# The attention loop written out, with the small attention two chains ahead and the expert routing between the last rounds

## What was changed

- The loop becomes one written-out list of steps, ORDER, made by `sequence()` from three kinds of round (with 2, 1 or 0 chains of B) and a PLAN. The first two rounds hold two chains of B, the next twelve one, the last two none.
- EXTRA places layer norm (N2S, N2N), transposes (ZT), gate (GL), ranks (RK) and scatter (SC) into rounds 14 and 15.
- QB and KB have two buffers; the copies of wq, wk and of A's values into wA and VA are gone, since addresses are constants. The deviation of this layer norm is taken by Ln and Exp instead of Sqrt.
- Experts: GpSimd copies the tile's 128x512 first weights, TensorE makes the hidden layer transposed by four matmuls, ScalarE's gelu writes it where the output matmuls read it; the four transposes and VectorE's copy per tile are gone. The expert weights are loaded into storage of their own once the last chain of B is added.

```diff
-STEPS = [
-    ("SA", 2, 1), ("SA", 1, 1), ("SA", 3, 0), ("SA", 3, 1), ("SA", 0, 0), ("SA", 2, 0), ("SA", 1, 0), ("SA", 0, 1),
...
+ROUND = {
+    2: [
...
+    1: [
+        ("QBs", 0), ("qA",), ("mB", 0), ("kA",), ("L", 0), ("PA", 2, 0), ("SB", 1, 0, 0), ("SB", 2, 0, 0), ("L", 1),
+        ("PA", 0, 0), ("r",), ("SB", 3, 0, 0), ("cw",), ("PA", 1, 1), ("SB", 0, 0, 0), ("TOT",), ("PA", 2, 1),
+        ("ct",), ("cf",), ("PA", 1, 0), ("VB", 0, 0), ("cfh",), ("SB", 2, 1, 0), ("SB", 0, 1, 0), ("cfl",),
+        ("PA", 0, 1), ("SB", 3, 1, 0), ("BC", 0, 0), ("SB", 1, 1, 0), ("BC", 1, 0), ("oA", 0), ("BC", 1, 1),
+        ("BC", 3, 1), ("VB", 1, 0), ("BC", 0, 1), ("BC", 3, 0), ("VA", 0, 0), ("PA", 3, 0), ("oB", 0), ("BC", 2, 0),
+        ("VA", 0, 1), ("BC", 2, 1), ("PB", 3, 0, 0), ("rB", 0), ("PA", 3, 1), ("VA", 1, 0), ("oA", 1), ("VA", 1, 1),
+        ("PB", 1, 1, 0), ("PB", 1, 0, 0), ("PB", 2, 1, 0), ("mA",), ("yA",), ("SA", 0, 0), ("PB", 3, 1, 0),
+        ("SA", 2, 0), ("SA", 3, 1), ("PB", 0, 1, 0), ("SA", 1, 1), ("sB", 0), ("SA", 0, 1), ("PB", 0, 0, 0),
+        ("SA", 1, 0), ("SA", 2, 1), ("SA", 3, 0), ("PB", 2, 0, 0), ("yB", 0)],
...
+PLAN = (2, 2, 1, 1, 1, 1, 1, 1, 1, 1, 1, 1, 1, 1, 0, 0)
+EXTRA = {14: [(2, ("N2S",)), (6, ("N2N", 0)), (8, ("N2N", 1)), (10, ("N2N", 2)), (12, ("N2N", 3)), (14, ("ZT", 0)), (18, ("ZT", 1)), (20, ("ZT", 2)), (22, ("ZT", 3)), (30, ("GL",)), (36, ("RK",)), (38, ("SC", 0))],
+         15: [(3, ("SC", 1)), (12, ("SC", 2)), (14, ("SC", 3))]}
...
-            with pe.Fori(0, ITERS - 1) as it:
-                steps(STEPS, it, Ring("body", it))
-            steps(EPI_STEPS, ITERS - 1, Ring("epilogue", ITERS - 1))
...
+            for key, c in ORDER:
+                kind = key[0]
...
-            def hidden(i, u, which):
+            def hidden(i, u):
 
-                pe.wait_ge(s_zs, i * 4 + (u + 1))
+                pe.wait_ge(s_w1s, i * 4 + (u + 1))
                 pe.wait_ge(s_hr, i * 4 + (u + 1))
-                t.matmul(ps[:, 2 + u % 2, :], zs[:, u % 2, :], w1e[:, bass.ds(which, 1), :].rearrange("p e f -> p (e f)"),
-                         start=True, stop=True).then_inc(s_hf, 1)
-
-            def hidden_transposed(i, u):
-                pe.wait_ge(s_hc, i * 4 + (u + 1))
-                pe.wait_ge(s_hr, i * 4 + (u + 3))
                 for f in range(FB):
-                    mm = t.transpose(ps[:, 4 + u % 2, f * P:(f + 1) * P], he[:, u % 2, f * P:(f + 1) * P], ident)
-                mm.then_inc(s_ht, 1)
+                    mm = t.matmul(ps[:, 2 + u % 2, f * P:(f + 1) * P],
+                                  w1s[:, u % 2, f * P:(f + 1) * P],
+                                  zsT[:, bass.ds(i * 4 + u, 1), :].rearrange("p s t -> p (s t)"), start=True, stop=True)
+                mm.then_inc(s_hf, 1)
...
-                    g.tensor_copy(zs[:, u, :], zsT[:, bass.ds(i * 2 + u, 1), :].rearrange("p s t -> p (s t)")).then_inc(s_zs, 1)
...
+                    g.tensor_copy(w1s[:, u % 2, :], w1e[:, bass.ds(which[u], 1), :].rearrange("p e f -> p (e f)")).then_inc(s_w1s, 1)
```

More of the change, by code:

```diff
@@ L1 @@
+from collections import Counter
 from contextlib import ExitStack
@@ L25 @@
 HDB = 8
-ITERS = BATCH * GROUPS
 EXPERTS, FF = 8, 512
@@ new lines @@
+ROUND = {
[31 rows of a table added]
+AHEAD = {
[15 rows of a table added]
+PLAN = (2, 2, 1, 1, 1, 1, 1, 1, 1, 1, 1, 1, 1, 1, 0, 0)
+EXTRA = {14: [(2, ("N2S",)), (6, ("N2N", 0)), (8, ("N2N", 1)), (10, ("N2N", 2)), (12, ("N2N", 3)), (14, ("ZT", 0)), (18, ("ZT", 1)), (20, ("ZT", 2)), (22, ("ZT", 3)), (30, ("GL",)), (36, ("RK",)), (38, ("SC", 0))],
+         15: [(3, ("SC", 1)), (12, ("SC", 2)), (14, ("SC", 3))]}
+A_CHAINS = GROUPS * BATCH
+B_CHAINS = GROUPS * BATCH
+SMALL = ("PB", "mB", "QBs", "SB", "VB", "oB", "rB", "sB", "yB")
+JH = [(j, h) for h in range(2) for j in range(HG)]
@@ new lines, with before @@
+AFTER = {"PA": [("qA",), ("kA",)], "mA": [("PA", j, h) for j, h in JH], "SA": [("mA",)], "r": [("L", 1)], "cw": [("r",)],
+         "TOT": [("cw",)], "ct": [("TOT",)], "cf": [("ct",)], "cfh": [("cf",)], "cfl": [("cfh",)], "BC": [("cfl",)],
+         "yA": [("oA", 0), ("oA", 1)], "mB": [("PB", j, h) for j, h in JH], "QBs": [("mB",)], "SB": [("QBs",)],
+         "oB": [("VB", 1)], "rB": [("oB",)], "sB": [("rB",)], "yB": [("sB",)]}
+def before(key):
+    if key[0] == "L":
+        return [("SA", j, key[1]) for j in range(HG)]
+    if key[0] == "VB":
+        return [("SB", j, key[1]) for j in range(HG)]
+    if key[0] == "VA":
+        return [("BC", 2 * key[1] + n, key[2]) for n in range(2)]
+    if key[0] == "oA":
+        return [("VA", key[1], 1)]
+    return AFTER.get(key[0], [])
@@ new lines, in sequence, with target, name, run @@
+def sequence():
+    done, seq = Counter(), []
+    starts = [sum(PLAN[:r]) for r in range(len(PLAN) + 1)]
+    def target(use, r, early):
+        small = use[0] in SMALL
+        if r + early >= len(PLAN):
+            return -1
+        if not small:
+            return r + early
+        return starts[r + early] + use[-1] if use[-1] < PLAN[r + early] else -1
+    def name(use):
+        return use[:-1] if use[0] in SMALL else use
+    def run(key, chain, rest):
+        while done[key] <= chain:
+            c = done[key]
+            for k in before(key):
+                if done[k] <= c and rest.get(k, -1) < c:
+                    run(k, c, rest)
+            if done[key] == c:
+                seq.append((key, c))
+                done[key] += 1
+    rounds = [(ROUND[PLAN[0]], AHEAD[PLAN[0]], -1)] + [(ROUND[n], AHEAD[n], r) for r, n in enumerate(PLAN)]
+    for uses, ahead, r in rounds:
+        marks = []
+        for i, use in enumerate(uses):
+            early = 1 if use in ahead else 0
+            marks.append((name(use), -1 if r + early < 0 else target(use, r, early)))
+        for i, (key, chain) in enumerate(marks):
+            seq += [(u, 0) for place, u in EXTRA.get(r, ()) if place == i]
+            rest = {}
+            for k, c in marks[i + 1:]:
+                rest[k] = max(rest.get(k, -1), c)
+            run(key, chain, rest)
+    return seq
@@ new lines @@
+ORDER = sequence()
+FILLS = ("SA", "PB", "BC", "SB", "qA", "kA", "PA", "ZT", "GL", "RK")
+COUNTED = ("SA", "SB", "PA", "PB", "BC")
+TILES = [u for u in ORDER if u[0][0] in FILLS]
+PLACE = {u: n for n, u in enumerate(TILES)}
+SLOTS = 3
+COUNT, FIRST, seen = {}, set(), Counter()
+for (_key, _chain) in ORDER:
+    if _key[0] in COUNTED:
+        seen[_key[0]] += 1
+        COUNT[_key, _chain] = seen[_key[0]]
+        if seen[_key[0]] % 8 == 1:
+            FIRST.add((_key, _chain))
+BANK_USES = {6: [("L", 0), ("TOT",), ("VA", 0, 0), ("VA", 1, 0), ("yA",)], 7: [("mA",), ("mB",), ("VB", 0), ("yB",)]}
@@ L160, in build, with all_of @@
+BANK_BEFORE = {}
+for _uses in BANK_USES.values():
+    _mine = [u for u in ORDER if u[0] in _uses]
+    BANK_BEFORE.update(zip(_mine[1:], _mine))
+LAST_SB = {_chain: _key for _key, _chain in ORDER if _key[0] == "SB"}
+assert all(c == COUNT[k, c] // 8 - (COUNT[k, c] % 8 == 0) for k, c in COUNT)
+def all_of(kind, pick, chain):
+    return max(COUNT[k, c] for k, c in COUNT if k[0] == kind and c == chain and pick(k))
 def build(nc, x, w_q, w_k, w_v, w_o, w_kgen, b_kgen, w_conv, b_conv, ln1_w, ln1_b, w_qkv, w_proj,
@@ L288, in build @@
         s_stg = [sem(f"projection_stored{n}") for n in range(2)]
-        s_qkB = sem("rows_loaded")
+        s_qkB = [sem(f"rows_loaded{n}") for n in range(2)]
         s_maxA = sem("maxA_taken")
@@ L377, in build @@
         yg = hT[:].rearrange("p (n d) -> p n d", d=D)
+        route = sb("route", [P, 80])
+        cmp = sb("cmp", [P, 480])
         slot = sb("slot", [P, NT], mybir.dt.int32)
         expert_of = sb("expert_of", [P, SLOT_TILES], mybir.dt.int32)
-        tot, tiles, upto, first, slot_f = (oB[:, 16 * n:16 * n + 16] for n in range(5))
-        cmp = rB
+        tot, tiles, upto, first, slot_f = (route[:, 16 * n:16 * n + 16] for n in range(5))
         hot = sb("hot", [P, EXPERTS, NT])
@@ L437, in _ @@
                 for r in range(3):
-                    sp.dma_start(rows[r][:, b * SEQ:(b + 1) * SEQ], stg[:, n % 2, parts[k][r], :].bitcast(F32)).then_inc(s_stg[n % 2], 16)
-            def spread_sums(it):
-                sp.wait_ge(s_oB, it + 2)
+                    sp.dma_start(rows[r][:, b * SEQ:(b + 1) * SEQ], stg[:, n % 2, parts[k][r], :]).then_inc(s_stg[n % 2], 16)
+            for c in range(B_CHAINS):
+                sp.wait_ge(s_oB, c + 1)
                 for j in range(HG):
                     sp.dma_start(rB[32 * j:32 * j + HDB, :], oB[32 * j + HDB:32 * j + 2 * HDB, :]).then_inc(s_lb, 16)
[L445 to L449, removed]
+            sp.wait_ge(s_acB, B_CHAINS)
             for e in range(0, EXPERTS, 4):
@@ L481, in _ @@
             pool.wait_ge(s_cst, 16)
-            g.tensor_copy(QB[:], col(7).broadcast_to([P, SEQ])).then_inc(s_pset, 1)
+            for n in range(2):
```

(216 more changed lines are left out.)

716 lines of the change are left out of this document (290 added, 426 removed), and 42 rows, old and new, of tables (AHEAD, ROUND, STEPS).

## What the kernel has to compute

```python
h = _dynamic_conv(hidden_states, ...)
scores = jnp.einsum('bhqd,bhckd->bhcqk', q, kc) * scale          # A
w = jax.nn.softmax(scores.astype(jnp.float32), axis=-1)
chunk_out = jnp.einsum('bhcqk,bhckd->bhcqd', w, vc)
sum_w = w.sum(axis=-1, keepdims=True)
out = (chunk_out * sum_w).sum(axis=2) / (sum_w.sum(axis=2) + 1e-09)
...
attn = softmax(einsum('bhnd,bhmd->bhnm', q, k) / sqrt(8))        # B
y = einsum('bhnm,bhmd->bhnd', attn, v) ... @ w_proj
...
logits = xf @ gate_w + gate_b                                    # experts
one_hot = jax.nn.one_hot(jnp.argmax(logits, axis=-1), E)
h = jax.nn.gelu(jnp.einsum('td,edh->teh', xf, w1), approximate=True)
y = jnp.einsum('teh,ehd->ted', h, w2)
out = jnp.einsum('te,ted->td', one_hot, y)
```

## The kernel as it stood

| what | value |
|---|---|
| time, median of 3 (lowest, highest) | 1071.46 us (1071.25, 1072.4) |
| profiled execution: its own time, its span | 1077.26 us, 1075.5 us |
| granted TensorE clock, mean | 0.92 |
| busy: PE, DVE, ACT, POOL | 871.6, 685.1, 465.6, 196.5 us |
| instructions: PE, DVE, ACT, POOL | 5686, 901, 622, 333 |
| DMA queues of instructions | 17 packets, 0.20 MB |
| share of the chain that ended last: PE, DVE, ACT, issue, DMA | 59%, 13%, 9%, 7%, 5% |

### One profiled run, no edit

How to read it: one execution, slowest core, us unless ns; L and a number is a source line. 1 busy time by engine, 2 the same in 40 slices (tenths; PEclk the granted TensorE clock), 3 DMA queues, 4 the chain that set the end, 5 groups by cost and what they waited for, 6 DMA issues and landing times.

```text
span 1075.5 us, 16258 instructions
## 1 busy us (share of the span) xinstructions
PE 871.6 (81%) x5686; PEld 427.7 (40%) x5687; DVE 685.1 (64%) x901; ACT 465.6 (43%) x622; POOL 196.5 (18%) x333
## 2 busy tenths in 40 slices
PE   2779999899998999999899998999985068807883
PEld 2434434244342434424244342433425045605552
DVE  5675776868668686776968769696644013323775
ACT  3327355463645537355463644627442022204451
POOL 5100220201102020220202202010100611050344
PEclk9789999999999999999999999999996579967996
DMA  7150000000000000000000000000004120010000
GB/s 203 66 183 1 18 17 0 17 0 17 8 9 17 0 17 0 17 17 0 17 0 17 14 3 17 0 17 0 17 4 156 39 64 25 20 49 1 10 10 20
DMA packets 29239, 29.79 MB, mean 28 GB/s; under 512 B 6404, under 2 KB 19207, under 8 KB 29223
## 3 DMA queue, kind: packets, MB, share of 16 engines
q1 hardware_dynamic: 19510, 18.62, 5.6%
q0 software_dynamic: 7696, 10.04, 3.6%
q10 hardware_dynamic: 2016, 0.93, 0.3%
HBM read 16.99 MB, written 11.53 MB: 27 GB/s over the span
## 4 chain that ended last, share of the span: by engine, by line
PE 59%; DVE 13%; ACT 9%; issue 7%; DMA 5%; SPq 4%; POOL 3%; DVEq 0%; ACTq 0%; POOLq 0%; PEldq 0%
PE ps L924 6%; PE ps L904 6%; DVE eA L1240 3%; PE ps L990 3%; DMA rB<-oB 3%; PE ps L936 3%; PE ps L883 3%; SPq L443 3%; PE ps L959 3%; PE ps L887 3%; PE ps L889 3%; PE ps L885 3%; DVE maxB L1231 3%; PE ps L1043 3%; PE ps L896 2%
## 5 line engine op out<-in xcount | busy, mean ns | idle before, releaser
L1235 DVE TENSOR_REDUCE maxA<-ps 128x16 bf16<-128x1024 f32 x128 | 153.4, 1219 | 27.1 <-PE ps L972 27.1
L1240 DVE TENSOR_TENSOR eA<-eA,ps 128x1024 f32<-128x1024 f32 x128 | 150.0, 1215 | 9.0 <-PE ps L947 9.0
L1231 DVE TENSOR_REDUCE maxB<-ps 128x2 bf16<-128x1024 f32 x128 | 149.0, 1221 | 0.2 <-PE ps L896 0.2
L673 ACT ACTIVATE eA<-ps 128x1024 f32<-128x1024 f32 x128 | 120.0, 1024 | 44.0 <-PE ps L889 44.0
L936 PE MATMUL ps<-eA,VA 128*32 128x512 f32 x1024 | 122.9, 598 | 11.1 <-ACT oA L695 11.1
L677 ACT ACTIVATE eB<-ps 128x1024 f32<-128x1024 f32 x128 | 123.8, 1023 | 1.3 <-PE ps L955 0.7
L1247 DVE TENSOR_TENSOR QBs<-QB,ps 128x512 fp32r<-128x512 f32 x16 | 11.0, 687 | 119.7 <-PE ps L862 119.7
L529 POOL TENSOR_TENSOR cr<-cr,cw 128x512 f32<-128x512 f32 x16 | 20.3, 1270 | 354.6 <-DVE cw L1244 354.6
L883 PE MATMUL ps<-QH,KH 64*128 64x512 f32 x256 | 74.3, 573 | 3.2 <-DVE maxB L1231 3.2
L924 PE MATMUL ps<-eB,VB 128*32 128x512 f32 x512 | 71.9, 687 | 0.1
L947 PE MATMUL ps<-cfl,spread 64*128 64x512 f32 x256 | 54.7, 466 | 15.0 <-ACT eB L677 7.7
(11 more groups left out here) (215 smaller groups left out, 1374.3 us busy)
## 6 DMA issues: line engine op xcount, KB each, us to landing
q_rows<-stg SPq DMA_DIRECT2D x12, 256.0 KB, 2.3
k_rows<-stg SPq DMA_DIRECT2D x12, 256.0 KB, 2.3
QB<-q_rows POOLq DMA_DIRECT2D x64, 48.0 KB, 2.0
KB<-k_rows POOLq DMA_DIRECT2D x64, 48.0 KB, 2.1
eA<-in_L_ffn_w_dram SPq DMA_DIRECT2D x2, 1024.0 KB, 7.9
by_expert<-cw POOLq DMA_DIRECT2D x1, 1536.0 KB, 8.4
v_all<-by_expert SPq DMA_DIRECT2D x3, 512.0 KB, 5.4
expert_out<-eB SPq DMA_DIRECT2D x6, 256.0 KB, 2.3
```

What stands on the lines that cost most here:

```text
L673: s.activation(eA[:, 2 * pair:2 * pair + 2, 2 * h + j % 2, :], t, ACT.Exp, scale=SCALE_A).then_inc(s_eA, 1)
L1231: v.tensor_reduce(top[:, h, :, 0:1], t, AX_X, ALU.max).then_inc(s_maxB, 1)
L1235: v.tensor_reduce(top[:, :, NCH * h:NCH * h + NCH], t.rearrange("p i (c k) -> p i c k", c=NCH), AX_X, ALU.max).then_inc(s_maxA, 1)
L1240: v.tensor_tensor(e, e, t, ALU.mult).then_inc(s_wts, 1)
```

## On the chip

New time over old: 0.9723, so faster.

| | before | after |
|---|---|---|
| time, median (lowest to highest) | 1071.47 us (1071.25 to 1072.4, 4 runs) | 1042.59 us (1037.73 to 1045.16, 4 runs) |
| ratio, 95% interval | | 0.9723 [0.9688, 0.9759] |
| profiled execution, span | 1077.26, 1075.5 us | 1045.16, 1043.4 us |
| start to the last sum of the attention outputs | 811.6 us | 844.1 us |
| from there to the first hidden matmul | 61.8 us | 6.9 us |

What follows compares the result with a forecast made beforehand. The prediction took the kernel as a chain of serial stages, with no engine filling a round. Loop, gap behind it and expert loop gave 1071 - 50 - 52 - 9 = 960 us, range 925 to 1000.

Steps and rivals of the forecast that it cites:

- longer lead-in: Start of the attention loop, with the small attention two chains ahead: costs some 12 us.
- Bound of the round: Plain attention round: spread stands beside another chain's work, 45.2 us becomes about 41.5; twelve rounds save 45 us.
- First two rounds against last two: Attention loop: a second small chain in each of the first two rounds, none in the last two, cancels roughly.
- Layer norm and routing in the free time of the last rounds: Last attention rounds: they fit mostly into free VectorE time, 20 us less than a full drain round took.
- Gap behind the loop: Last small-attention sum to first hidden matmul: 62.5 us, of which about 10 stay; 52 less.
- Expert loop: Expert loop of 24 tiles, 70.9 us: transposes leave, back edge stays, GpSimd copies more; 8 to 10 us less.
- Instructions fetched as they run: Slower case, chance 0.05: sixteen written-out rounds each pause 8 us for instructions, 128 us lost, about 1088 us.

## Looking back

### Why the prediction fell short

The direction was right, the time was 82.6 us off, and nearly all of that is the attention loop. It was forecast to end 50 us earlier; in the profiled executions it ended 32.5 us later (844.1 against 811.6). The two other terms came out: 54.9 us less between the loop and the expert loop (52 forecast), 8.4 us less in the expert loop (9 forecast). The loop's terms against the trace, from one output of the large attention to another:

| stretch | forecast | before | after | difference |
|---|---|---|---|---|
| start to the third output: longer lead-in, two rounds with a second small chain | +12, second chains set against the last two rounds | 215.8 us | 248.3 us | +32.5 |
| third to fourteenth: eleven of the twelve plain rounds | -45 for twelve | 504.8 us | 497.9 us | -6.9 |
| fourteenth to sixteenth: no small chain, layer norm and routing put in | -20 | 87.4 us | 95.2 us | +7.8 |

The forecast terms add up to -53, which was put at 50; neither the 12 nor the 20 was read from a row. The first line is good to a few us only, since the first output came at 132.3 to 138.6 us in the four kernels that are alike up to there.

The gain of 29 us has two sources. The larger is the rest of the change: with the new expert loop alone in the old kernel the time fell by 15 us, and with the loop written out as well, but no lead, by 18 to 21. The smaller is what the change is built around: the two-chain lead and the routing between the last rounds together are worth 10 us (1052.25 without, 1042.59 with), since hiding the routing gave 34.6 us and the lead it needs cost 25.0 (1077.22 us with the lead and the routing behind the loop).

- **Bound of the round (wrong, 45 us).** I wrote that a plain round (one chain of each attention) would fall from 45.2 to about 41.5 us, as the spread of the small attention's sums would stand beside work of another chain. Eleven plain rounds of the changed kernel average 45.25 us, 44.76 at full clock, the same as with the loop written out in the old order of steps (44.77). The step that failed: from "another chain's work stands beside it" I concluded that nothing waits. But ScalarE works in order, and its wait for the spread DMA still stood ahead of a copy of the large attention that TensorE needs. With that one step moved behind the copy, a round at full clock took 43.20 us and the kernel 1029.74 us, 12.9 less. The Trainium skill, "DMA: Bandwidth & Descriptors", section Rules for kernel authors, advises to issue a DMA early and to wait late on its semaphore; the trace agrees, with 1.56 us less per round. The rest of the 3.7 us that I took off the round was shown by no row, and what holds the round at 43.20 us is open.
- **First two rounds against last two (wrong).** I wrote that a second small chain in the first two rounds and none in the last two cancel roughly. The first two took 62.4 and 61.5 us, 16 to 17 more than a plain round each, though the second small chain added at most 12.5 to 13.8 us of busy time to any engine (TensorE, modelled). In the first of them the chain of waits stays on VectorE for 16.0 us in a row, with row maxima of both attentions and the weights of the large one in turn, and it passes through a spread by DMA again. The last two gave back 11 us in all: with the lead and the routing behind the loop, the last two steps from output to output were 48.7 and 28.6 us, against 44.7 and 43.5 in the kernel without the lead. My reading is that a round of the large attention alone is a serial chain, in whose gaps the small one had been running; but the 48.7 us also stand at a granted clock of 0.86, against 1.00 for the 44.7, and no run separates the two. Together with the longer lead-in this is the 25 us that the lead costs.
- **Layer norm and routing in the free time of the last rounds (wrong, 18 us).** I took VectorE's idle time as room. The round before the last was 66.6 us with the routing and 48.7 without: 17 us of the routing's own pieces lie on the chain of waits. Moving the layer norm behind the product that it seemed to delay changed nothing (1045.81 us), so in the two places tried it is the work that counts and not the place.
- **Gap behind the loop (right).** I forecast 62.5 us to become about 10; 61.8 became 6.9.
- **Expert loop (right).** I forecast 8 to 10 us less, mostly for the transposes that leave; 70.9 became 62.5. At a granted clock of 1.00 four tiles took 11.05 us before and 9.49 after, 9.4 us in 24 tiles, as forecast. That the whole loop came so near to it is partly luck with the clock: its mean was 0.92 before and 0.88 in the changed kernel, while with the new expert loop alone in the old kernel it was 0.97, the loop took 57.3 us and the kernel 15 us less.
- **Instructions fetched as they run (did not happen).** The instruction queues went from 17 to 56 packets (0.20 to 0.79 MB), and the share of "issue" in the chain fell from 7% to 4%; in the attention rounds of the changed kernel no such piece is longer than 0.14 us, where 8 us per round would have been needed. The Trainium skill, "Runtime: NRT & Kernel Launch", section Instruction fetch mechanics, says that sequential code is streamed ahead and a boundary mostly hidden; the trace agrees with that 4%.

The sum that the runs give, in ratios to the kernel before times 1071.5 us: expert loop -15, writing out -6 and new order +3 (neither clear of the intervals), lead +24, routing hidden -36; together -30.

Open: why a round with two small chains takes 16 to 17 us more and not 12.5 to 13.8 was not tried by itself, nor which wait holds the plain round at 43.2 us once the inversion is moved.

### What to carry to other kernels

Work that is moved out of a round gives back only what it held on that round's chain of waits; here the two rounds that lost a small chain kept 77.3 of their 88.3 us, and the two that gained one grew by 16 to 17 us each. Idle time of an engine is not room for a serial stage: add up the stage's own pieces, since here 17 us of them stayed on the round's chain and made it 18 us longer. And when a wait is meant to be hidden, look through each in-order engine for what stands right behind that wait.

### What the runs showed of the hardware that I had not expected

TensorE's granted clock fell to half even in the middle of dense rounds. Two stretches of one plain round of the changed kernel, and the first of them again in the round that followed (columns: window, us, busy us (count) of PE, PEld, DVE, ACT and POOL, granted clock, DMA share, GB/s):

```profile
321.00:324.00 3.00, 2.01 (x12) 0.91 (x12) 2.72 (x4) 2.91 (x4) 0.00 (x0) 0.98 0.00 0
324.00:327.00 3.00, 3.00 (x16) 0.93 (x20) 3.00 (x3) 0.00 (x0) 2.55 (x6) 0.50 0.19 48
...
367.37:370.37 3.00, 2.01 (x12) 0.91 (x12) 2.72 (x4) 2.90 (x4) 0.00 (x0) 1.00 0.00 0
```

Ahead of the fall TensorE was busy 2.01 of 3 us, with waits for score tiles; the clock of 324 to 327 us is the lower level, 1.2 GHz. The next round has the same waits at the same place, again 2.01 us busy of 3, and its clock stayed at 1.00, so they alone do not bring the fall. It happened so in three of eleven plain rounds, which then took 46.4 us and not 44.76. In the expert loop the same instructions took 58.0 us at a granted clock of 0.96 (lead undone) and 62.5 at 0.88 (changed kernel), with a pause of 1.6 us behind every four tiles in both. A shortened wait can also be followed by more falls: with ScalarE's inversion of the spread sums moved behind the copy, eight of eleven rounds had a granted clock of 0.93 to 0.96, against four without that step, and a third of the 1.56 us was lost again on average. What decides which pause is followed by the lower clock, no run here shows. Single executions of the changed kernel range over several microseconds (1037.73 to 1045.16).
